# A decoder layer on one core: where the last pair's scores are put, and which engine finishes the third last pair

## The chip, the cores and the metric

One Trainium2 chip, one of its NeuronCores. The metric is the device time of one execution in microseconds. Five engines work from queues of their own and meet only at semaphores: TensorE (PE, matmuls), VectorE (DVE), ScalarE (ACT), GpSimd (POOL) and SyncE (SP, which issues the DMAs). Matmul results lie in PSUM, in eight banks; everything else lies in SBUF.

## The reference

The input x has 16 blocks of 128 tokens with 512 channels. Three parts follow each other, each with a residual: an RWKV time mix, a cross attention with 16 heads of 32 channels over a context of 128 tokens for each block, and an FFN with quantized activations and ternary weights. The change lies between the second and the third part. Cut to what matters:

```python
# cross attention, for one block
q = x @ Wq.T + bq;  k = ctx @ Wk.T + bk;  v = ctx @ Wv.T + bv      # 16 heads of 32
scores = clip(q @ k.T / sqrt(32), -50, 50)
scores = where(keep, scores, -50)
probs  = softmax(scores)
delta  = rs * ((probs @ v) @ Wo.T + bo)
delta  = (delta - mean) / sqrt(var + 1e-5) * ln_gamma + ln_beta
x = x + delta

# FFN, bitlinear(x) = quantized(layer_norm(x)) @ ternary(w).T + b
h = gelu(bitlinear(layer_norm(x), w1, b1))       # 512 -> 2048
x = x + bitlinear(h, w2, b2)                     # 2048 -> 512
```

## The kernel before, in words

The cross attention runs over eight pairs of blocks (0 to 7) in a software pipeline of four stages. In one step TensorE projects pair p (queries and keys in PFa and PFb, which are the two halves of the four banks F; values in PFa), scores and weighs pair p-1 in the four banks S, and multiplies pair p-2's result by the output weights (project_out, banks 0 and 1 of S). `run_to_last` (L1388) runs the steps; in the last one pair 7 is projected, pair 6 attends, and pair 5 is normalized, scaled, shifted and added to x. What is left (pair 7's attention, the finish of pairs 6 and 7) is done in `finish` of each engine, written out by hand and woven together with the first steps of the FFN. That weave is where the change is.

The steps of a pair r, in the names of the code: scores(r, b) for block b = 0, 1 (TensorE, L1698, 32 small matmuls into all four banks of S); clip (VectorE, L1856, from PSUM to the SBUF tile E); attend (ScalarE, L1533, the exponential in place); weigh (TensorE, L1714, weighted values and row sums into two banks of S); attended (VectorE, L1865, reciprocal and product, o); high_out (ScalarE, L1584) and low (VectorE, L1852), which split o into two halves; project_out (TensorE, L1685); copy_delta (ScalarE, L1578, frees the banks); last_stats and last_norm (VectorE) with a power on GpSimd between them; normalize_delta (ScalarE, L1590); then scale (last_gain, L1894), shift (L1898) and sum (add_last, L1902). In the loop these three are VectorE's; for pairs 6 and 7 they are GpSimd's, spread over steps 4 to 9 of the FFN (L1512 to L1523). quantize (L1908) makes one eighth of the ternary weights in each step, with two VectorE operations.

The FFN runs over the 16 blocks in a pipeline of five stages: front (VectorE and GpSimd: statistics, scale, bias pieces), turn_x (TensorE transposes) and copy_x (ScalarE); product (TensorE, 16 matmuls into all four banks F), gelu (ScalarE); center and square (ScalarE) with middle (VectorE); turn_h, copy_h; out. In the text turn_x(1), product(1), gelu(1) mean those of FFN block 1. The FFN transposes of the first two blocks use bank 3 of F, product uses all of F, and the later transposes and the out matmuls use S.

Each engine takes its queue in order. TensorE's order in finish is: project_out(6), scores(7, 0), turn_x(0), scores(7, 1), product(0), weigh(7, 0), weigh(7, 1), turn_x(1), product(1), project_out(7), turn_x(2). Since scores and project_out share the banks S, scores(7, 0) waits for copy_delta(6) (through the semaphore delta), and scores(7, 1) for the clip of block 0.

Of the kernel before, what the change touches and what calls it, by code (L numbers as in the profile page):

```python
# [25 lines left out]
ALU = mybir.AluOpType  # L26
# [3 lines left out]
B, T, C = 16, 128, 512  # L30
# [1252 lines left out]
def cross_parts(nc, a, x_out, persist, space, psum, ctx, semaphores):  # L1283
# [4 lines left out]
    def sem(name):  # L1288

        semaphores.append(ctx.enter_context(nc.semaphore("c_" + name)))  # L1290
        return semaphores[-1]
# [46 lines left out]
    shd = sb("shd", [P, 2])  # L1338
    shf = sb("shf", [P, 2])
    ident, mhalf = persist["ident"], persist["mhalf"]  # L1340
    PFa, PFb, S = psum["X0"], psum["X1"], psum["S"]

    wload = {n: sem(f"wload_{n}") for n in "qkvo"}
    wsplit_hi = sem("wsplit_hi")
# [12 lines left out]
    v_ready = sem("v_ready")  # L1357
    scores_done = sem("scores_done")
    clipped = sem("clipped")
    exps = sem("exps")  # L1360
    pv_done = sem("pv_done")
    rec_ready = sem("rec_ready")
# [124 lines left out]
    def gpsimd(pool):  # L1487
        def inverse(n):
            pool.wait_ge(var_eps, n + 1)
            pool.tensor_tensor(rsf[:, :], vef[:, :], mhalf[:, 0:2], ALU.pow).then_inc(rstd, 1)  # L1490

        def step(n, p, q, r):
            if r is not None:
                pool.wait_ge(d_var, r + 1)
                pool.tensor_tensor(rsd[:, :], ved[:, :], mhalf[:, 0:2], ALU.pow).then_inc(d_pow, 1)
            if n is not None:
                inverse(n)

        def finish(f):
            run_to_last(pool, step)  # L1500
            pool.wait_ge(q_ready, NC * PAIRS)
            pool.wait_ge(cl_ready, PAIRS)
            f["open"]()
            f["step"](0)
            step(None, None, PAIRS - 1, PAIRS - 2)
            f["step"](1)
            f["middle"](0)
            f["front"](2)
            f["step"](3)
            step(None, None, None, PAIRS - 1)  # L1510
            at = 4
            for r, t in ((PAIRS - 2, d), (PAIRS - 1, d_last)):  # L1512
                f["step"](at)
# [12 lines left out]
        return {"rstd": inverse, "run": finish}  # L1526

    def scalar(act):
# [89 lines left out]
        def finish(f):  # L1618
            last = PAIRS - 1
            run_to_last(act, step)  # L1620
            copy_delta(last - 1)
            f["copy_x"](0)
            attend(last, 0)
            attend(last, 1)
            normalize_delta(last - 1)
            f["gelu"](0)
            f["copy_x"](1)
            f["center"](0)
            f["square"](0)
            high_out(last)  # L1630
            f["gelu"](1)
            f["center"](1)
            f["square"](1)
            copy_delta(last, d_last)
            f["copy_x"](2)
            f["copy_h"](0)
            f["step"](4)
            normalize_delta(last, d_last)
            f["rest"](5)
# [4 lines left out]
    def tensor(pe):  # L1644
# [37 lines left out]
                mm = pe.matmul(ps, os_[1][:, k, T * b:T * b + T], W["o"][0][:, k, :], start=False, stop=k == NC - 1)  # L1682
            return mm

        def project_out(r):  # L1685
            if isinstance(r, int) and r == 0:
                pe.wait_ge(wsplit_lo, 4)
                pe.wait_ge(bias_lo, 2)
            pe.wait_ge(oh_ready, r + 1)
            for b in range(2):  # L1690
                add_row(S[:, b, :])
                out_high(S[:, b, :], b)
                if b == 0:
                    pe.wait_ge(ol_ready, r + 1)
                mm = out_low(S[:, b, :], b)
            mm.then_inc(out_done, 1)

        def scores(q, b):  # L1698

# [104 lines left out]
        def finish(f):  # L1804
            last = PAIRS - 1
            run_to_last(pe, step)
            project_out(last - 1)
            scores(last, 0)
            pe.wait_ge(k_ready, NC * PAIRS)
            pe.wait_ge(v_ready, PAIRS)  # L1810
            f["turn_x"](0)
            scores(last, 1)
            pe.wait_ge(ternary, PAIRS)
            f["product"](0)
            weigh(last, 0)
            weigh(last, 1)
            f["turn_x"](1)
            f["product"](1)
            project_out(last)
            pe.wait_ge(o_ready, 2 * PAIRS)  # L1820
            f["turn_x"](2)
            pe.wait_ge(delta, PAIRS)
            f["rest"](3)
# [4 lines left out]
    def vector(dve):  # L1828
# [27 lines left out]
        def clip(q, b):  # L1856

            dve.wait_ge(scores_done, 2 * q + b + 1)
            if b == 0:
                if reached(q, 1):  # L1860
                    dve.wait_ge(pv_done, 2 * q)
            dve.tensor_scalar(E[b][:, :, :, :].rearrange("p j k t -> p (j k t)"), S[:, :, :].rearrange("p j n -> p (j n)"),  # L1862
                                             upper[:, bass.ds(q * 2 + b, 1)], -LIMIT, ALU.min, ALU.max).then_inc(clipped, 1)

        def attended(q, b):  # L1865

# [61 lines left out]
            dve.tensor_scalar(ones2[:, :], wide(mhalf[:, 0:1], [P, T]), -2.0, None, ALU.mult).then_inc(bias_lo, 1)  # L1928

        def step(n, p, q, r):  # L1930
            if p is not None and reached(p, 2):
                low(p, cs, flat(ct), ch_ready, cl_ready)
                low(p, xs, PFb[:, :], xh_ready, xl_ready)
# [12 lines left out]
            if q is not None:  # L1946
# [1 line left out]
                quantize(0 if first else q + 1)  # L1948
                attended(q, 0)
                attended(q, 1)  # L1950
            if r is not None:
                last_gain(r)
            if q is not None:
                low(q, os_, o[:, :, :, :].rearrange("p k b t -> p (k b t)"), oh_ready, ol_ready)
                if first:
                    quantize(1)
            if r is not None:
                add_last(r)

        def wipe():  # L1960
# [26 lines left out]
        def rest(f):  # L1987
            dve.wait_ge(setup, 8)
            last = PAIRS - 1
            run_to_last(dve, step)  # L1990
            f["open"]()
            f["step"](0)
            clip(last, 0)
            last_stats(last - 1)
            clip(last, 1)
            last_norm(last - 1)
            f["step"](1)
            attended(last, 0)
            attended(last, 1)
            f["middle_variance"](0)  # L2000
            f["middle"](0)
            low(last, os_, o[:, :, :, :].rearrange("p k b t -> p (k b t)"), oh_ready, ol_ready)
            f["middle_scale"](0)
            f["front"](2)
            f["step"](3)
            last_stats(last, d_last)
            last_norm(last)
            f["rest"](4)
# [522 lines left out]
```

## Time and profile before

| | us |
|---|---|
| median of 3 runs (875.24 to 876.9) | 876.15 |
| the profiled execution | 875.0 |
| its span, first to last instruction | 873.2 |
| TensorE busy (matmuls) | 827.3 (95%) |
| VectorE busy | 738.1 (85%) |
| ScalarE busy | 505.0 (58%) |
| GpSimd busy | 139.1 (16%) |
| mean granted clock of TensorE | 0.98 |

How to read it: the RWKV part runs to about 440 us, the cross attention to about 700, the hand-over to about 750, and the FFN to the end. A busy share is an average over these parts; in the hand-over the engines take turns waiting for each other, so the rows of that stretch count. Times in rows are us from the start of the span. A row of a timeline has the start, the busy time, the engine, the line, the operation with its output and inputs, how many instructions are merged, and in brackets how long the engine was idle before it and what ended that.

### The profile page before, as it was taken

The numbers are of one execution on the slowest core, as the hardware profiler recorded it, in microseconds if no ns is written. First come the engines' busy times: TensorE is split into PE (matmuls) and PEld (weight loads), VectorE is DVE, ScalarE is ACT, GpSimd is POOL, SyncE is SP. The second block draws the span as 40 slices with busy tenths as digits, with TensorE's granted clock in tenths as the row PEclk, the third lists the DMA queues.
The fourth block names the chain that finished last, engine by engine and source line by source line (L and its number), as shares of the span: only waits on it lengthen the run. The fifth ranks groups of instructions, "written<-read, shape, count | busy, mean of one in ns | idle before, by whom it ended". The sixth has DMA issues, their size and how long they took to land.

```text
span 873.2 us, 23820 instructions
## 1 busy us (share of the span) xinstructions
PE 827.3 (95%) x10117; PEld 666.5 (76%) x10134; DVE 738.1 (85%) x1206; ACT 505.0 (58%) x728; POOL 139.1 (16%) x197
## 2 busy tenths in 40 slices
PE   7898999999999999999889999999999978999997
PEld 6798988888898888889777788888888845444453
DVE  5987989899898989986575689889888979999995
ACT  5566372846546374643535436435444457999995
POOL 1001020100102010100102000000000123676441
PEclk9899999999999999999879999999999989999999
DMA  8330112030211202023140340430232120242311
GB/s 256 126 110 19 44 34 90 15 110 15 69 44 50 75 14 86 15 86 108 65 170 2 146 162 8 146 144 29 115 144 97 39 98 25 87 143 98 109 67 55
DMA packets 36553, 72.41 MB, mean 83 GB/s; under 512 B 6081, under 2 KB 6977, under 8 KB 35433
## 3 DMA queue, kind: packets, MB, share of 16 engines
q1 hardware_dynamic: 35912, 68.93, 23.9%
q0 software_dynamic: 544, 2.10, 0.6%
q8 instruction: 73, 1.20, 0.5%
q14 instruction: 24, 0.19, 0.1%
HBM read 58.39 MB, written 12.58 MB: 81 GB/s over the span
## 4 chain that ended last, share of the span: by engine, by line
PE 72%; DVE 16%; issue 5%; POOL 4%; ACT 1%; DMA 1%; DVEq 0%; POOLq 0%; SPq 0%; ACTq 0%
PE P L62 11%; PE P L63 9%; PE P L64 9%; PE S L750 6%; PE S L2290 5%; PE P L2276 4%; POOL sm L378 3%; DVE xf L1026 3%; DVE E L1862 2%; PE S L636 2%; PE S L1723 2%; PE S L62 2%; PE S L63 2%; PE S L64 2%; PE S L1710 2%
## 5 line engine op out<-in xcount | busy, mean ns | idle before, releaser
L378 POOL TENSOR_TENSOR sm<-sm,mhalf 128x16 f32<-128x16 f32 x8 | 30.6, 3828 | 303.7 <-DVE sm L1121 303.7
L2290 PE MATMUL S<-wq,hqT 128*128 128x512 bf16 x255 | 59.9, 380 | 2.6 <-ACT hqT L2214 2.2
L750 PE MATMUL S<-R,K 64*64 64x32 f32 x3072 | 57.2, 223 | 2.8 <-DVE K L1072 1.7
L750 PEld LDWEIGHTS S<-R,K 64*64 64x64 f32 x3072 | 51.5, 137 | 10.4 <-issue 4.7
L2276 PE MATMUL P<-wq,xqT 128*128 128x512 bf16 x240 | 56.1, 387 | 2.3 <-ACT xqT L2192 1.2
L1862 DVE TENSOR_SCALAR E<-S,upper 128x2048 f32<-128x2048 f32 x16 | 37.6, 2349 | 24.2 <-PE S L1710 24.0
L1536 ACT ACTIVATE E<-E 128x2048 f32<-128x2048 f32 x16 | 30.6, 1913 | 45.3 <-DVE E L1862 45.3
L1868 DVE RECIPROCAL rec<-S 128x512 f32<-128x512 f32 x16 | 53.6, 3350 | 1.8 <-PE S L1725 1.8
L1026 DVE TENSOR_TENSOR xf<-P,xx 128x1024 f32<-128x1024 f32 x40 | 48.7, 1218 | 7.3 <-PE P L657 7.2
L1033 DVE TENSOR_TENSOR xf<-xf,xnT 128x1024 f32<-128x1024 f32 x40 | 49.1, 1227 | 1.1
L2276 PEld LDWEIGHTS P<-wq,xqT 128*128 128x128 bf16 x256 | 24.7, 100 | 29.3 <-issue 2.7
L2290 PEld LDWEIGHTS S<-wq,hqT 128*128 128x128 bf16 x256 | 23.2, 98 | 29.3 <-issue 3.2
L1069 DVE TENSOR_TENSOR R<-R,D 128x256 f32<-128x256 f32 x96 | 40.2, 419 | 5.2 <-PE S L750 5.1
L413 ACT ACTIVATE wch<-wch 128x512 f32<-128x512 f32 x32 | 20.1, 629 | 38.7 <-DMA wch<-in_wff 38.5
L62 PE MATMUL P<-cxl,Xqh 128*128 128x256 f32 x128 | 39.3, 307 | 3.2 <-DVE cxl L1854 1.9
L1072 DVE TENSOR_TENSOR K<-K,D 128x256 f32<-128x256 f32 x96 | 40.0, 416 | 0.0
L62 PE MATMUL P<-xkl,Wkh 128*128 128x256 f32 x128 | 38.8, 303 | 0.0
L62 PE MATMUL P<-xrl,Wrh 128*128 128x256 f32 x128 | 38.5, 301 | 0.0
L62 PE MATMUL P<-xgl,Wgh 128*128 128x256 f32 x128 | 37.5, 293 | 0.7 <-ACT V L584 0.7
L64 PE MATMUL P<-cxh,Xqh 128*128 128x256 f32 x128 | 37.1, 290 | 0.0
L62 PE MATMUL P<-ccl,Xkh 128*128 128x256 f32 x128 | 37.1, 290 | 0.0
L63 PE MATMUL P<-cxh,Xql 128*128 128x256 f32 x128 | 37.1, 290 | 0.0
(300 smaller groups left out, 2701.0 us busy)
## 6 DMA issues: line engine op xcount, KB each, us to landing
wch<-in_wff SPq DMA_DIRECT2D x32, 256.0 KB, 3.1
cwch<-in_wff SPq DMA_DIRECT2D x8, 1024.0 KB, 7.0
xt<-in_x SPq DMA_DIRECT2D x8, 512.0 KB, 4.5
y<-in_x SPq DMA_DIRECT2D x8, 512.0 KB, 3.6
out<-y SPq DMA_DIRECT2D x8, 512.0 KB, 3.3
cxt<-out SPq DMA_DIRECT2D x8, 512.0 KB, 4.1
ct<-in_ctx SPq DMA_DIRECT2D x8, 512.0 KB, 5.1
cxr<-out SPq DMA_DIRECT2D x8, 512.0 KB, 7.0
```

The lines of the kernel that those rows point to most:

```text
L62: pe.matmul(out, wh, xl, start=first, stop=False)
L63: pe.matmul(out, wl, xh, start=False, stop=False)
L64: return pe.matmul(out, wh, xh, start=False, stop=last)
L378: pool.tensor_tensor(sm[:, 2, :], sm[:, 1, :], mhalf[:, 0:2 * H], ALU.pow).then_inc(y_rstd, 1)
L750: mm = pe.matmul(ps[half_rows(side), par, b, k, :], K[head_rows(par), r % 2, at:at + HALF], right_tokens(par, g, side, i), start=True, sto ...
L1026: dve.tensor_tensor(xf[(j + 1) % 2][:, :, :].rearrange("p k t -> p (k t)"), ps[:, :], xx[:, :, :].rearrange("p k t -> p (k t)"), ALU.mult) ...
L1033: dve.tensor_tensor(eights(out), eights(out), xn_now(), ALU.add).then_inc(xf_ready, 1)
L1069: dve.tensor_tensor(right, right, wide(decay.unsqueeze(2), right.shape), ALU.mult).then_inc(R_up, 1)
L1862: dve.tensor_scalar(E[b][:, :, :, :].rearrange("p j k t -> p (j k t)"), S[:, :, :].rearrange("p j n -> p (j n)"), upper[:, bass.ds(q * 2 + ...
L1868: dve.reciprocal(rec[:, b, :], S[:, 2 * b + 1, :]).then_inc(rec_ready, 1)
L2276: pe.matmul(Hp[:, cols], xqT[t % 2][:, k, :], w1q[:, k, cols], start=k == 0, stop=False)
L2290: mm = pe.matmul(O[:, :], hqT[b % 2][:, k, :], w2q[:, k, :], start=k == 0, stop=k == NF - 1)
```

## The change

On TensorE the scores of pair 7 no longer wait for the copy of pair 6's result. Those of block 0 go into the banks 2 and 3 of F (free since the last key projection was read) and the banks 2 and 3 of S (free when attended(6, 1) has read them); they stand ahead of project_out(6). Those of block 1 go into all four banks of F, between the two halves of project_out(6). The clip of block 0 is cut in two, one for each pair of banks. After that TensorE's order is weigh(7, 0), turn_x(0), weigh(7, 1), product(0), project_out(7), turn_x(1), product(1), turn_x(2). ScalarE and VectorE are put in matching orders. The scale, shift and sum of pair 5 leave VectorE's last step and stand first in GpSimd's finish, ahead of the clearing of the FFN's bias tiles.

```diff
         # gpsimd, finish
             run_to_last(pool, step)
+            r = PAIRS - 3
+            pool.wait_ge(d_norm, 2 * (r + 1))
+            pool.tensor_tensor(d, d, wide(lng), ALU.mult).then_inc(d_affine, 1)
+            pool.wait_ge(d_affine, 2 * r + 1)
+            pool.tensor_tensor(d, d, wide(lnb), ALU.add).then_inc(d_affine, 1)
+            pool.wait_ge(d_affine, 2 * (r + 1))
+            pool.wait_ge(xr_in, 16 * (r + 1))
+            pool.tensor_tensor(xr, xr, d, ALU.add).then_inc(x2_ready, 1)
             pool.wait_ge(q_ready, NC * PAIRS)
             f["open"]()
...
         # scalar, finish
+            attend(last, 0)
             copy_delta(last - 1)
+            attend(last, 1)
             f["copy_x"](0)
-            attend(last, 0)
-            attend(last, 1)
+            f["gelu"](0)
+            f["center"](0)
+            high_out(last)
+            f["square"](0)
             normalize_delta(last - 1)
-            f["gelu"](0)
             f["copy_x"](1)
-            f["center"](0)
-            f["square"](0)
-            high_out(last)
+            copy_delta(last, d_last)
             f["gelu"](1)
             f["center"](1)
             f["square"](1)
-            copy_delta(last, d_last)
             f["copy_x"](2)
             f["copy_h"](0)
...
         # tensor
+        def last_scores_first():
+            pe.wait_ge(q_ready, NC * PAIRS)
+            pe.wait_ge(k_ready, NC * PAIRS)
+            pe.wait_ge(o_ready, 2 * (PAIRS - 1))
+            score_banks([F[:, 2, :], F[:, 3, :], S[:, 2, :], S[:, 3, :]], 0)
+        def last_scores_second():          # called between the halves of project_out
+            pe.wait_ge(v_ready, PAIRS)
+            pe.wait_ge(first_clipped, 1)
+            score_banks([F[:, j, :] for j in range(4)], 1)
         # tensor, finish
-            project_out(last - 1)
-            scores(last, 0)
-            pe.wait_ge(k_ready, NC * PAIRS)
-            pe.wait_ge(v_ready, PAIRS)
+            last_scores_first()
+            project_out(last - 1, last_scores_second)
+            pe.wait_ge(delta, last)
+            weigh(last, 0)
             f["turn_x"](0)
-            scores(last, 1)
+            weigh(last, 1)
             pe.wait_ge(ternary, PAIRS)
             f["product"](0)
-            weigh(last, 0)
-            weigh(last, 1)
+            project_out(last)
             f["turn_x"](1)
             f["product"](1)
-            project_out(last)
...
         # vector, last step of the loop
-            if r is not None:
+            if r is not None and not ending:
                 last_gain(r)
...
-            if r is not None:
+            if ending:
+                clip_last_first()          # two halves: F[:, 2:4], then S[:, 2:4]
+            elif r is not None:
                 add_last(r)
         # vector, finish
             f["open"]()
+            clip_last_second()
             f["step"](0)
-            clip(last, 0)
+            attended(last, 0)
+            attended(last, 1)
             last_stats(last - 1)
-            clip(last, 1)
+            low(last, ...)
             last_norm(last - 1)
             f["step"](1)
-            attended(last, 0)
-            attended(last, 1)
             f["middle_variance"](0)
             f["middle"](0)
-            low(last, ...)
             f["middle_scale"](0)
```

## Rows read from the trace of the kernel before

**Rows 1.** Chain of waits (start, us, engine, output, line), pieces between 716 and 750.
```profile
716.53 3.37 DVE rec L1868
...
749.89 0.50 DVE fxm L2349
```

**Rows 2.** Timeline of TensorE between 695 and 740 us.
```profile
695.79 0.40 PE L1660 MATMUL S<-bias,ones 128*128 128x512 f32 x1
...
703.11 1.17 PE L1710 MATMUL S<-Q,Kx 32*128 32x128 f32 x32 [1.21 <-ACT d L1582]
...
709.16 5.11 PE L2276 MATMUL P<-wq,xqT 128*128 128x512 bf16 x15 [0.33 <-issue]
...
725.82 0.50 PE L1660 MATMUL S<-bias,ones 128*128 128x512 f32 x1 [2.29 <-ACT coh L1588]
...
732.59 1.08 PE L1682 MATMUL S<-Xoh,col 128*128 128x512 f32 x4
...
735.94 3.40 PE L2276 MATMUL P<-wq,xqT 128*128 128x512 bf16 x15
```

**Rows 3.** Busy time by stretch: PE, PEld, DVE, ACT, POOL, clock, DMA share, GB/s.
```profile
705.00:710.00 5.00, 2.92 (x34) 2.22 (x36) 4.45 (x8) 2.44 (x3) 0.72 (x1) 0.58 0.42 138
...
760.00:780.00 20.00, 19.78 (x132) 9.47 (x132) 19.05 (x41) 19.35 (x24) 16.20 (x22) 1.00 0.30 106
```

**Rows 4.** Timeline of VectorE between 680 and 707 us.
```profile
682.36 1.28 DVE L1911 TENSOR_SCALAR below<-cwch,bounds 128x2048 bf16<-128x2048 f32 x1
683.67 2.35 DVE L1913 SCALAR_TENSOR_TENSOR wq<-cwch,bounds,below 128x2048 bf16<-128x2048 f32 x1
...
694.24 1.21 DVE L1896 TENSOR_TENSOR d<-d,lng 128x1024 f32<-128x1024 f32 x1
...
699.27 0.68 DVE L2317 BATCH_NORM_STATS2 fst<-fxt 128x6 f32<-128x512 f32 x1
...
704.34 2.35 DVE L1862 TENSOR_SCALAR E<-S,upper 128x2048 f32<-128x2048 f32 x1 [1.65 <-PE S L1710]
```

**Rows 5.** Timeline of ScalarE between 680 and 736 us.
```profile
680.22 1.52 ACT L1593 ACTIVATE d<-d,shd,rsd 128x512 f32<-128x512 f32 x2 [1.07 <-DVE shd L1892]
...
714.62 1.28 ACT L2186 ACT_TABLE_LOAD   x1
...
724.71 1.06 ACT L1588 ACTIVATE coh<-o 128x1024 fp32r<-128x1024 f32 x1 [1.10 <-DVE o L1873]
725.67 1.95 ACT L2186 ACTIVATE g<-P,s 128x2048 f32<-128x2048 f32 x1
...
730.01 1.91 ACT L2220 ACTIVATE sq<-gc 128x2048 bf16<-128x2048 f32 x1
...
734.82 0.60 ACT L2191 ACTIVATE xqT<-S 128x512 bf16<-128x512 int16 x1
```

**Rows 6.** Timeline of ScalarE at the start of the kernel.
```profile
0.74 1.28 ACT L615 ACT_TABLE_LOAD   x1 [0.74 <-PEq L2524]
7.25 1.52 ACT L615 ACTIVATE xt<-xt,shift_r,rsf 128x512 f32<-128x512 f32 x2 [5.22 <-DVE shift_r L993]
```

**Rows 7.** Timeline of GpSimd between 700 and 755 us.
```profile
703.62 0.21 POOL L2140 CAST pieces<-pres 128x12 bf16<-128x12 f32 x1
...
725.34 1.28 POOL L2153 TENSOR_TENSOR xb<-fxr,b 128x512 f32<-128x512 f32 x1
...
751.47 3.35 POOL L1515 TENSOR_TENSOR d<-d,lng 128x1024 f32<-128x1024 f32 x1
```

**Rows 8.** Timeline of GpSimd between 415 and 472 us.
```profile
415.90 2.90 POOL L378 TENSOR_TENSOR sm<-sm,mhalf 128x16 f32<-128x16 f32 x1 [43.65 <-DVE sm L1121]
...
467.37 4.87 POOL L378 TENSOR_TENSOR sm<-sm,mhalf 128x16 f32<-128x16 f32 x1 [47.90 <-DVE sm L1121]
```

**Rows 9.** Timeline of VectorE at 467 us.
```profile
467.20 2.29 DVE L1835 TENSOR_TENSOR Xol<-E,Xoh 128x2048 fp32r<-128x2048 f32 x1
```

**Rows 10.** One line's instructions: duration ns min/median/max, first and last start, form.
```profile
L2323 DVE TENSOR_SCALAR fxt<-fxt,fmv x16: 475/478/781, 700.3 to 842.4; 128x512 f32<-128x512 f32 x16
```

More of the change, by code:

```diff
@@ L1340, in cross_parts @@
     ident, mhalf = persist["ident"], persist["mhalf"]
-    PFa, PFb, S = psum["X0"], psum["X1"], psum["S"]
+    PFa, PFb, F, S = psum["X0"], psum["X1"], psum["F"], psum["S"]
     wload = {n: sem(f"wload_{n}") for n in "qkvo"}
@@ L1359, in cross_parts @@
     clipped = sem("clipped")
+    first_clipped = sem("first_clipped")
     exps = sem("exps")
@@ L1500, in finish @@
             run_to_last(pool, step)
+            r = PAIRS - 3
+            pool.wait_ge(d_norm, 2 * (r + 1))
+            pool.tensor_tensor(d[:, :, :], d[:, :, :], wide(lng[:, :].unsqueeze(1), [P, 2, C]), ALU.mult).then_inc(d_affine, 1)
+            pool.wait_ge(d_affine, 2 * r + 1)
+            pool.tensor_tensor(d[:, :, :], d[:, :, :], wide(lnb[:, :].unsqueeze(1), [P, 2, C]), ALU.add).then_inc(d_affine, 1)
+            pool.wait_ge(d_affine, 2 * (r + 1))
+            pool.wait_ge(xr_in, 16 * (r + 1))
+            pool.tensor_tensor(xr[:, :, :], xr[:, :, :], d[:, :, :], ALU.add).then_inc(x2_ready, 1)
             pool.wait_ge(q_ready, NC * PAIRS)
@@ L1683, in out_low, with project_out @@
             return mm
-        def project_out(r):
+        def project_out(r, between=None):
             if isinstance(r, int) and r == 0:
@@ L1695, in project_out, with score_banks @@
                 mm = out_low(S[:, b, :], b)
+                if b == 0 and between is not None:
+                    between()
             mm.then_inc(out_done, 1)
+        def score_banks(banks, b):
+            for k in range(NC):
+                for j in range(4):
+                    rows = slice(XD * j, XD * j + XD)
+                    mm = pe.matmul(banks[j][:, T * k:T * k + T], K[rows, k, T * b:T * b + T], Q[rows, k, T * b:T * b + T],
+                                   start=True, stop=True)
+            mm.then_inc(scores_done, 1)
+        def last_scores_first():
[7 more added lines that the diff above has]
+            score_banks([F[:, j, :] for j in range(4)], 1)
         def scores(q, b):
@@ L1863, in clip, with clip_last_first, clip_last_second @@
                                              upper[:, bass.ds(q * 2 + b, 1)], -LIMIT, ALU.min, ALU.max).then_inc(clipped, 1)
+        def clip_last_first():
+            q = PAIRS - 1
+            dve.wait_ge(scores_done, 2 * q + 1)
+            dve.wait_ge(pv_done, 2 * q)
+            dve.tensor_scalar(E[0][:, 0:2, :, :].rearrange("p j k t -> p (j k t)"), F[:, 2:4, :].rearrange("p j n -> p (j n)"),
+                              upper[:, 2 * q:2 * q + 1], -LIMIT, ALU.min, ALU.max).then_inc(first_clipped, 1)
+            dve.tensor_scalar(E[0][:, 2:4, :, :].rearrange("p j k t -> p (j k t)"), S[:, 2:4, :].rearrange("p j n -> p (j n)"),
+                              upper[:, 2 * q:2 * q + 1], -LIMIT, ALU.min, ALU.max).then_inc(clipped, 1)
+        def clip_last_second():
+            q = PAIRS - 1
+            dve.wait_ge(scores_done, 2 * q + 2)
+            dve.tensor_scalar(E[1][:, :, :, :].rearrange("p j k t -> p (j k t)"), F[:, :, :].rearrange("p j n -> p (j n)"),
+                              upper[:, 2 * q + 1:2 * q + 2], -LIMIT, ALU.min, ALU.max).then_inc(clipped, 1)
         def attended(q, b):
@@ L1930, in step @@
         def step(n, p, q, r):
+            ending = isinstance(r, int) and r == PAIRS - 3
             if p is not None and reached(p, 2):
@@ L1991, in rest @@
             f["open"]()
+            clip_last_second()
             f["step"](0)
-            clip(last, 0)
+            attended(last, 0)
+            attended(last, 1)
             last_stats(last - 1)
-            clip(last, 1)
+            low(last, os_, o[:, :, :, :].rearrange("p k b t -> p (k b t)"), oh_ready, ol_ready)
             last_norm(last - 1)
             f["step"](1)
-            attended(last, 0)
-            attended(last, 1)
             f["middle_variance"](0)
             f["middle"](0)
-            low(last, os_, o[:, :, :, :].rearrange("p k b t -> p (k b t)"), oh_ready, ol_ready)
             f["middle_scale"](0)
```

## The prediction

> **What bounds the kernel now.** I read the page first (span, busy shares, granted clock), then the chain of waits around the change, then the timelines of TensorE, VectorE, ScalarE and GpSimd from 680 to 750 us. The change touches only the hand-over from cross attention to FFN. In the chain, the part from the first reciprocal of the last pair at 716.53 to the scaling of an FFN row block at 749.89 belongs mostly to VectorE [rows 1]: the reader is to see that VectorE's queue, not TensorE's, sets the time there. From 760 on TensorE is busy 19.78 of 20 us at full clock [rows 3], so whatever moves the start of that stretch moves the end of the kernel by the same amount. The row to follow is therefore TensorE's third FFN product, product(2), which starts at 735.94 [rows 2]. It needs copy_x(2), which ScalarE starts at 734.82 [rows 5]; that stands behind copy_delta(7), the copy of the last result, whose last matmul began at 732.59 and took 1.08 [rows 2].
>
> **The change, part by part.**
>
> *What leaves VectorE.* Three 128x1024 operations of pair 5 (scale, shift, sum), the first 1.21 us [rows 4], 3.6 us together. Beside this, the idle before the clip at 704.34 (1.65 us, [rows 4]) can go, because the scores no longer wait for copy_delta(6). TensorE's idle of 1.21 us before those scores [rows 2] goes too.
>
> *What GpSimd gets.* The same three operations, first in its finish. It may start when ScalarE has normalized pair 5: 680.22 plus 1.52, so 681.75 [rows 5]. No row shows the 128x1024 form by itself: 128x512 took 1.28, the 128x1024 form in the FFN 3.35 [rows 7]. Twice 1.28 is 2.56, and part of 1.28 is fixed, so I take 2.4, with 3.35 as the upper end. GpSimd's next work (clearing the bias tiles) moves from 686 to about 692; the nine bias DMAs that SP issues behind it still land before product(0), so I price that at nothing; a late product(0) would be the cost if not.
>
> *What these three collide with.* VectorE does two 2048-wide SBUF operations in just this stretch, the comparison at 682.36 and the ternary weights at 683.67 [rows 4]. Do they share something with GpSimd? A GpSimd power took 2.90 alone and 4.87 when it began at 467.37 [rows 8], 0.17 us into a VectorE subtraction with two SBUF inputs that lasted until 469.49 [rows 9]: the 1.97 us more are its remaining 2.1 us. The other way round, the tensor-by-scalar row of the FFN takes 0.475 normally and up to 0.781 [rows 10]. So each can hold up the other. That a two-input VectorE operation is also held up by GpSimd no row shows; its price lies between 0 and one GpSimd operation.
> The Trainium skill, "SBUF — State Buffer", section "SBUF: two separate sides", states the rule: VectorE and GpSimd share a port pair as an exclusive lock, taken by whoever comes first and held for the instruction, and a VectorE operation needs it in a two-port mode or with two SBUF inputs. The rows agree for the cases they show; by that rule both VectorE operations wait, and without it only the first.
> I take both, since the two-input form is the one that blocked GpSimd at 467. Then: first GpSimd operation 681.8 to 684.2; the comparison starts at 684.2 and ends at 685.5; the second GpSimd operation, already waiting, runs to 687.9; the ternary operation starts at 687.8 instead of 683.67, 4.1 late. Attended(6,1), which ended just before 694.24 [rows 4], ends at about 698.2. Price for one operation blocked alone: 1.8 instead of 4.1.
>
> *The new order up to gelu(0).* TensorE is done with the values of pair 7 at 695.8 [rows 2] and now waits for attended(6,1), because the first scores go into its banks: to 698.2. (With 1.8 instead of 4.1, attended is at 696.0 and the wait is 0.2.) Behind the waiting scores stand project_out(6) and everything else on TensorE. Scores 1.1, then project_out(6), which took from 695.79 to 701.90 (6.1; the end is 703.11 less the idle of 1.21, [rows 2]), with the second scores (1.1) between its halves: end at 706.5. The copy of the result took 1.2, so weigh(7,0) starts at 707.7; a weighing takes 1.9 (product(0) ended at 714.6, and the reciprocal that waits for weigh(7,0) began at 716.53, [rows 1, 2]). The second scores end at 703.4; the clip takes 2.35 to 705.8, and only then front(0) begins. It took 4.56 from its start at 699.27 to the last bias piece at 703.83 [rows 4, 7], so the pieces are there at 710.4, turn_x(0) ends at 710.6, weigh(7,1) (1.9) at 712.5, and product(0) at full clock (3.4 and 0.3 for the bias rows) at 716.2. So gelu(0) starts at about 716.3. Before, it was the load of the activation table at 714.62 plus 1.28, 715.9 [rows 5]. I leave the load out of the new path: at the kernel's start the load was done at 2.02 and its activation came at 7.25, after 5.22 us of waiting [rows 6], so a load doesn't wait for its operation's semaphore; if it does, 1.3 more. All the new order thus buys at gelu(0) is eaten by the later front(0) and by the collision.
>
> *From gelu(0) to product(2).* Here the order turns against the kernel. Before, product(1) stood ahead of project_out(7) on TensorE, and gelu(1) ran at 725.67 [rows 5]. Now project_out(7) stands ahead of turn_x(1) and product(1), and it needs high_out(7), which ScalarE does after gelu(0) and center(0): 4.34 (from 725.67 to 730.01, the same pair of operations on block 1) and 1.06 for high_out [rows 5]: 716.3 + 5.4 = 721.7. TensorE idles 5 us and then needs what project_out(7) took after its idle of 2.29, from 725.82 to 733.67, 7.85 [rows 2]: 729.6. Transposes 0.4, copy_x(1) 1.1 (734.82 to 735.94, [rows 2, 5]), product(1) 3.7: gelu(1) at 734.8, 9.1 later than before. ScalarE then does center(1) and square(1), 6.35 in all (to 731.92 and 0.1 for the read of the sum, [rows 5]), ahead of copy_x(2): 741.1; 1.1 more and product(2) starts at 742.2 against 735.94: **6.3 later**.
>
> *The clock.* TensorE idles some 5 us before that product (turn_h(0) ends near 736.5). Before, in 705 to 710, after its two idle spells, the granted clock was 0.58 [rows 3], between the levels of 1.2 and 2.4 GHz, and product(0) took 5.11 instead of 3.40 [rows 2]. I add the same 1.7 once; none if the clock holds, and another 1.7 if product(0) also meets it.
>
> Sum: 6.3 + 1.7 = 8.0. The VectorE work taken away is not on the path any more, so it gives nothing back; front(2) and front(3) wait for nothing new. The profiled execution took 875.0 (span 873.2 and 1.8 around it), 1.15 below the median of 876.15; I add the 8.0 to the median: **884.2**.
>
> **The rivals.** (1) *No collision, or only the first operation held up*: attended(6,1) comes at 696.0 at the latest, and 2.3 of the 8.0 go: 881.9. For it: no row shows a two-input VectorE operation waiting for GpSimd. (2) *Faster, because VectorE stays the bound*: the chain is VectorE's from 716.53 to 749.89 [rows 1], and 3.6 us leave its queue. If the ScalarE and TensorE queues had room, the end would come 3.6 earlier, 872.5. It decides at gelu(0): product(2) would hold its old place only if gelu(0) began about 6.3 before 716.3, at 710.0, and by the order above the pieces of front(0) alone come at 710.4. (3) *About the same*: no collision (-2.3), no clock loss in product(2) (-1.7), and project_out(7) at full clock (6.1 instead of 7.85): 2.2 over, 878.4, and a little luck would take it within 0.2%. (4) *Later still*: GpSimd at 3.35 each (two of them on the path, +1.9) and a half-clock product(0) (+1.7): 887.8. The change may also miss its aim without harm: that is (3).
>
> **How the numbers follow.** Chances: my forecast 0.50, (1) 0.30, (4) 0.08, (3) 0.06, (2) 0.06. What can be told from no change here is about 0.2%, 1.75 us. Forecast, (1) and (4) are slower; of (3) I count nearly all as the same. So slower 0.88, same 0.06, faster 0.06. The range reaches from between (3) and (1) nearly to (4): 879.3 to 887.3; what lies outside are (2), (3) and half of (4).
>
> **What would show it.** GpSimd's three operations from 681.8 to about 692, and the ternary operation starting near 687.8, not 683.7; if it starts near 685.5, (1). TensorE idle about 2.4 us before the first scores. Gelu(0) near 716, its table load long before. TensorE idle about 5 us before project_out(7), released by high_out(7); gelu(1) near 735; product(2) near 742, waiting for ScalarE's copy_x(2), with a granted clock under 1.0. I am wrong if gelu(1) starts before 728 or if product(2) is not held by ScalarE.

## The result and the profile after

The changed kernel takes 888.56 us (median of 4, 887.52 to 889.23) against 875.69 us for the kernel before beside it: ratio 1.0147, 95% interval 1.0127 to 1.0167. It is 12.9 us slower, where 8.0 were forecast; the time lies 1.3 us over the upper end of the range. Its profiled execution took 888.93 us, its span 887.1, its mean granted clock 0.977.

Executions differ before they reach anything that the change touches: the second clip of pair 6 begins at 680.10 us in the profile of before and at 681.47 in that of after, behind the same instructions. Of 13.9 us between the two spans, 1.4 are therefore not the change's. Below, "in before's time" means a start of after less 1.37.

VectorE of after, the rows that answer to [rows 4] (start, us, engine, line, operation, idle before it and its end):

```profile
681.47 2.35 DVE L1890 TENSOR_SCALAR E<-S,upper 128x2048 f32<-128x2048 f32 x1
683.73 2.94 DVE L1954 TENSOR_SCALAR below<-cwch,bounds 128x2048 bf16<-128x2048 f32 x1
686.71 4.37 DVE L1956 SCALAR_TENSOR_TENSOR wq<-cwch,bounds,below 128x2048 bf16<-128x2048 f32 x1
691.00 3.34 DVE L1911 RECIPROCAL rec<-S 128x512 f32<-128x512 f32 x1
...
698.43 0.69 DVE L1916 TENSOR_TENSOR o<-S,rec 128x512 f32<-128x512 f32 x1
```

GpSimd of after in the same stretch:

```profile
683.18 2.41 POOL L1504 TENSOR_TENSOR d<-d,lng 128x1024 f32<-128x1024 f32 x1 [2.09 <-ACT d L1602]
685.67 3.25 POOL L1506 TENSOR_TENSOR d<-d,lnb 128x1024 f32<-128x1024 f32 x1
689.00 4.32 POOL L1509 TENSOR_TENSOR cxr<-cxr,d 128x1024 f32<-128x1024 f32 x1
```

The reader is to see two engines taking turns. `below` (the comparison) took 1.28 and `wq` (the ternary weights) 2.35 before [rows 4]; now each also holds the wait for the GpSimd operation that is running, and GpSimd's second and third operations hold the wait for `below` and `wq`. Read as ends: 685.59 GpSimd, 686.67 VectorE, 688.92 GpSimd, 691.08 VectorE, 693.32 GpSimd. The clip before and the reciprocal behind, which read PSUM, keep their 2.35 and 3.34 us, though 0.6 us of the clip and 2.2 us of the reciprocal lie beside the same GpSimd operations.

TensorE of after, the rows that answer to [rows 2]:

```profile
699.27 0.38 PE L1713 MATMUL P<-Q,Kx 32*128 32x128 f32 x2 [1.95 <-DVE o L1916]
...
700.68 0.79 PE L1669 MATMUL S<-bias,ones 128*128 128x512 f32 x1
701.27 0.63 PE L1686 MATMUL S<-Xol,coh 128*128 128x512 f32 x1
...
705.12 1.17 PE L1713 MATMUL P<-Q,Kx 32*128 32x128 f32 x32
706.22 0.50 PE L1669 MATMUL S<-bias,ones 128*128 128x512 f32 x1
706.55 0.39 PE L1686 MATMUL S<-Xol,coh 128*128 128x512 f32 x1
...
708.41 1.07 PE L1691 MATMUL S<-Xoh,col 128*128 128x512 f32 x4
...
715.28 3.63 PE L2321 MATMUL P<-wq,xqT 128*128 128x512 bf16 x16
...
724.62 0.80 PE L1669 MATMUL S<-bias,ones 128*128 128x512 f32 x1 [5.38 <-ACT coh L1597]
...
732.59 1.07 PE L1691 MATMUL S<-Xoh,col 128*128 128x512 f32 x4
...
734.97 3.61 PE L2321 MATMUL P<-wq,xqT 128*128 128x512 bf16 x16 [1.01 <-ACT xqT L2237]
...
746.12 6.10 PE L2321 MATMUL P<-wq,xqT 128*128 128x512 bf16 x16 [5.93 <-ACT xqT L2237]
```

and its granted clock by stretch (columns as in [rows 3]):

```profile
700.00:705.00 5.00, 5.00 (x29) 3.73 (x24) 3.88 (x6) 2.24 (x3) 0.00 (x0) 0.66 0.35 112
705.00:710.00 5.00, 4.48 (x46) 3.34 (x45) 3.56 (x6) 1.29 (x2) 0.20 (x1) 1.00 0.00 0
...
725.00:730.00 5.00, 5.00 (x13) 3.84 (x13) 4.75 (x16) 2.87 (x4) 1.71 (x5) 0.50 0.00 0
745.00:750.00 5.00, 3.88 (x10) 1.40 (x11) 4.78 (x15) 2.74 (x5) 1.80 (x2) 0.50 0.01 3
```

Three longer waits of TensorE (1.95, 5.38 and 5.93 us), and behind each a stretch at half clock: a share of 0.50 is the level of 1.2 GHz. The same f32 row of 128x512 takes 0.63 us in the first half of project_out(6) and 0.39 in the second.

ScalarE of after, the rows that answer to [rows 5]:

```profile
714.36 1.28 ACT L2231 ACT_TABLE_LOAD   x1
719.29 1.97 ACT L2231 ACTIVATE g<-P,s 128x2048 f32<-128x2048 f32 x1 [3.65 <-PE P L2324]
...
723.52 1.04 ACT L1597 ACTIVATE coh<-o 128x1024 fp32r<-128x1024 f32 x1
...
738.96 1.97 ACT L2231 ACTIVATE g<-P,s 128x2048 f32<-128x2048 f32 x1 [3.22 <-PE P L2324]
...
745.23 0.58 ACT L2236 ACTIVATE xqT<-S 128x512 bf16<-128x512 int16 x1
```

The table load is over 3.65 us before gelu(0) needs it. From gelu(0) to gelu(1) 19.67 us pass; before it was 9.8, and product(1) now waits behind project_out(7).

### The profile page after: what moved, and what is told of

Read it like the earlier page. It is cut to its first block, busy times and chain, and to the rows that moved or that the text cites. A ratio compares the mean times of both kernels' runs of the same rounds, so it can differ in the third digit from the quotient of the medians.

```text
span 887.1 us, 23839 instructions
## 1 busy us (share of the span) xinstructions
PE 833.7 (94%) x10134; PEld 667.9 (75%) x10134; DVE 738.9 (83%) x1204; ACT 504.2 (57%) x728; POOL 149.1 (17%) x200
## 4 chain that ended last, share of the span: by engine, by line
PE 73%; DVE 15%; issue 5%; POOL 3%; ACT 3%; DMA 0%; DVEq 0%; POOLq 0%; ACTq 0%
PE P L62 10%; PE P L63 9%; PE P L64 9%; PE S L750 6%; PE S L2335 5%; PE P L2321 5%; DVE xf L1026 3%; DVE E L1890 3%; POOL sm L378 3%; PE S L636 2%; PE S L1686 2%; PE S L1687 2%; PE S L62 2%; PE S L63 2%; PE S L64 2%
## 5 line engine op out<-in xcount | busy, mean ns | idle before, releaser
L2321 PE MATMUL P<-wq,xqT 128*128 128x512 bf16 x256 | 60.4, 391 | 6.9 <-ACT xqT L2237 6.9
L2335 PE MATMUL S<-wq,hqT 128*128 128x512 bf16 x256 | 61.8, 388 | 2.6 <-ACT hqT L2259 2.0
L750 PE MATMUL S<-R,K 64*64 64x32 f32 x3072 | 57.5, 223 | 2.6 <-DVE K L1072 1.8
L1890 DVE TENSOR_SCALAR E<-S,upper 128x2048 f32<-128x2048 f32 x14 | 32.9, 2350 | 21.9 <-PE S L1740 21.7
L413 ACT ACTIVATE wch<-wch 128x512 f32<-128x512 f32 x32 | 20.1, 629 | 36.1 <-DMA wch<-in_wff 36.1
L2404 DVE TENSOR_REDUCE s<-gc 128x1 f32<-128x2048 f32 x16 | 36.3, 2271 | 4.1 <-ACT gc L2248 4.0
L2231 ACT ACTIVATE g<-P,s 128x2048 f32<-128x2048 f32 x16 | 31.4, 1965 | 11.8 <-PE P L2324 11.7
```

Of the source, the lines that this page charges most:

```text
L750: mm = pe.matmul(ps[half_rows(side), par, b, k, :], K[head_rows(par), r % 2, at:at + HALF], right_tokens(par, g, side, i), start=True, sto ...
L2321: pe.matmul(Hp[:, cols], xqT[t % 2][:, k, :], w1q[:, k, cols], start=k == 0, stop=False)
L2335: mm = pe.matmul(O[:, :], hqT[b % 2][:, k, :], w2q[:, k, :], start=k == 0, stop=k == NF - 1)
```

## The experiments

Theory A: the GpSimd operations hold up VectorE (the collision). Theory C: TensorE's lower clock level is a cost of its own, for each of its longer waits. Theory D: the order, project_out(7) ahead of product(1), puts 9 us of TensorE work between the first two gelus. "Over before" is the difference of medians against the kernel before as it ran beside the same set. The last five columns are from the profiles, in us from the start of the second clip of pair 6: where o(6,1), the result of attended(6,1), and three later steps start, and where the span ends. The end leaves out what differs ahead of the clip, but it is one execution each.

| run | median | over before | ratio, 95% interval | o(6,1) starts | gelu(0) | gelu(1) | product(2) | end |
|---|---|---|---|---|---|---|---|---|
| before | | 0 | | 13.5 | 35.8 | 45.6 | 55.8 | 193.1 |
| after | 888.56 | 12.9 | 1.0147 (1.0127, 1.0167) | 17.0 | 37.8 | 57.5 | 64.6 | 205.6 |
| old_early | 880.62 | 5.3 | 1.0058 (1.0039, 1.0077) | 17.0 | 41.8 | 51.5 | 61.6 | 199.1 |
| old_late | 875.24 | -0.1 | 1.0004 (0.9994, 1.0015) | 13.5 | 35.2 | 44.5 | 54.5 | 192.1 |
| new_late | 883.54 | 8.2 | 1.0078 (1.0051, 1.0106) | 13.5 | 34.2 | 53.8 | 60.9 | 201.8 |
| new_vector | 886.13 | 10.8 | 1.0114 (1.0096, 1.0132) | 13.5 | 35.0 | 54.3 | 61.5 | 202.3 |
| fill_out | 884.18 | 8.1 | 1.0091 (1.0074, 1.0108) | 17.0 | 37.8 | 54.7 | 61.8 | 202.6 |
| fill_product | 885.57 | 9.4 | 1.0117 (1.0101, 1.0134) | 17.0 | 37.9 | 57.5 | 64.6 | 202.0 |
| fill_both | 883.17 | 8.0 | 1.0093 (1.0077, 1.011) | 17.0 | 37.8 | 54.7 | 63.1 | 200.5 |
| fill_fit | 881.12 | 4.8 | 1.0059 (1.0041, 1.0076) | 17.0 | 37.8 | 54.7 | 61.9 | 199.2 |
| new_order | 884.51 | 8.4 | 1.0106 (1.0089, 1.0123) | 17.0 | 37.8 | 52.4 | 60.0 | 198.6 |
| new_order_late | 878.18 | 3.0 | 1.0044 (1.0022, 1.0066) | 13.5 | 34.2 | 48.9 | 56.4 | 195.1 |
| undo_order | 877.68 | 1.3 | 1.0017 (1.0005, 1.0029) | 17.0 | 36.2 | 46.5 | 55.4 | 192.7 |
| undo_order_late | 873.97 | -2.4 | 0.9970 (0.9951, 0.9990) | 13.5 | 34.2 | 43.9 | 53.1 | 191.5 |
| best_early | 873.94 | -1.3 | 0.9986 (0.9975, 0.9996) | 16.9 | 34.9 | 44.8 | 53.2 | 190.4 |
| best_late | 870.71 | -5.4 | 0.9943 (0.9924, 0.9963) | 13.5 | 31.4 | 41.3 | 49.7 | 186.8 |

### The collision by itself

old_early is the kernel before with the three operations taken from VectorE's last step and put first in GpSimd's finish, as in the change:

```diff
             run_to_last(pool, step)
+            pool.wait_ge(d_norm, 2 * (r + 1))
+            pool.tensor_tensor(d, d, wide(lng), ALU.mult).then_inc(d_affine, 1)
...
```

> The kernel before with one part of the change alone: the gain, shift and sum of pair 5 go to GpSimd, first in its list of last work; scores, order and all else as before. Theory A (the collision): GpSimd's three operations lie beside the two ternary operations of VectorE, which are held up again (`below` about 2.9 us where before has 1.28, `wq` about 4.4 where it has 2.35), so attended(6,1), project_out(6) and all behind start up to 3.7 us late, and the 3.6 us that VectorE is spared come too late to give it back: 878 to 882 us against 875.7. Rival B (the work that VectorE gives up pays for the collision, or more): 872.5 to 876.

old_late, and new_late in the changed kernel, add one line, so that GpSimd starts when VectorE's last ternary operation is done:

```diff
+            pool.wait_ge(ternary, PAIRS)
             pool.wait_ge(d_norm, 2 * (r + 1))
```

> As the run above, but GpSimd begins its three operations only once the last ternary operation is done (it waits for the count of `ternary`). Theory A: `below` and `wq` are back at 1.28 and 2.35 us, VectorE is spared 3.6 us of work and nothing is late: 873.5 to 876.5 us. Rival (the three operations cost on GpSimd wherever they stand, by its own queue or by the late store of that pair): 878 or more, as in the run above.

> The changed kernel with GpSimd's three operations held until the last ternary operation is done; the early scores and the new order stay. Theory A: `wq` ends 3.7 us sooner, and 3 to 4 us of the change's 12.9 go: 884.5 to 886 us. The rest (8 to 9 us) would then belong to the new order of the last pair: project_out(7) ahead of product(1), and TensorE at its lower clock level. Rival (the collision is covered, the order does it all): 888 to 889. Rival (the collision does it all): 877 or less.

new_vector gives the three operations back to VectorE in the changed kernel:

```diff
-            if r is not None and not ending:
+            if r is not None:
                 last_gain(r)
...
             if ending:
                 clip_last_first()
-            elif r is not None:
+            if r is not None:
                 add_last(r)
```

> The changed kernel with gain, shift and sum of pair 5 back on VectorE (the gain ahead of low(6), shift and sum behind the first clip of the last pair), so that the early scores and the new order stand alone. Theory A: no collision, but 3.6 us of VectorE's time in front of low(6) and the second clip: 885.5 to 887.5 us, still 10 us or more over the kernel before. Rival (what the change loses, it loses on GpSimd): within 2 us of the kernel before, 874 to 878.

VectorE and then TensorE in old_early:

```profile
682.63 2.94 DVE L1919 TENSOR_SCALAR below<-cwch,bounds 128x2048 bf16<-128x2048 f32 x1
685.61 4.37 DVE L1921 SCALAR_TENSOR_TENSOR wq<-cwch,bounds,below 128x2048 bf16<-128x2048 f32 x1
```

```profile
699.18 0.79 PE L1668 MATMUL S<-bias,ones 128*128 128x512 f32 x1 [2.96 <-ACT coh L1596]
699.77 0.63 PE L1685 MATMUL S<-Xol,coh 128*128 128x512 f32 x1
...
709.36 1.17 PE L1718 MATMUL S<-Q,Kx 32*128 32x128 f32 x32 [1.21 <-ACT d L1590]
```

VectorE in old_late, and GpSimd, held until the ternary operation is done:

```profile
682.30 1.28 DVE L1920 TENSOR_SCALAR below<-cwch,bounds 128x2048 bf16<-128x2048 f32 x1
683.61 2.35 DVE L1922 SCALAR_TENSOR_TENSOR wq<-cwch,bounds,below 128x2048 bf16<-128x2048 f32 x1
...
686.05 2.39 POOL L1504 TENSOR_TENSOR d<-d,lng 128x1024 f32<-128x1024 f32 x1 [6.38 <-DVE wq L1922]
688.52 2.38 POOL L1506 TENSOR_TENSOR d<-d,lnb 128x1024 f32<-128x1024 f32 x1
690.98 2.40 POOL L1509 TENSOR_TENSOR cxr<-cxr,d 128x1024 f32<-128x1024 f32 x1
```

Theory A holds. Early, the operations cost 5.3 us in the old order; late, the medians show nothing, with all three at 2.38 to 2.40 us and `below` and `wq` at 1.28 and 2.35. In the new order early against late is 12.9 against 8.2 by the medians, 205.6 against 201.8 by the ends. The direct delay at o(6,1) is 3.4 us (16.97 against 13.53). In old_early the rest is TensorE's: it waits 2.96 us for project_out(6), begins it at half clock (0.63 a row), and takes 8.97 us for it (699.18 to 709.36 less 1.21) where before took 6.1. new_late came out a little lower than expected. new_vector shows that without GpSimd the new order still loses 10.8 us, so the collision isn't the main loss. How much the work taken from VectorE is worth stays uncertain: in the old order nothing by the medians and 1.0 us by the ends (old_late, 192.1 against 193.1), between 0.6 us (product(2) in the two profiles) and 2.6 us (the medians, with new_late's executions 6 us apart) in the new one.

### The clock by itself

These fill TensorE's idle time with matmuls whose result is overwritten; the computation and its order are those of the changed kernel.

```diff
             f["product"](0)
+            pe.wait_ge(o_ready, 2 * last + 1)
+            for k in range(20):
+                pe.matmul(S[:, 1, :], W["o"][1][:, k % NC, 0:P], W["o"][0][:, k % NC, :], start=True, stop=True)
             project_out(last)
...
         # FFN step, behind turn_h(0)
+            if b == 0:
+                for k in range(24):
+                    pe.matmul(O[:, :], w2q[:, k % NF, 0:P], w2q[:, k % NF, :], start=True, stop=True)
             if t is not None:
                 product(t)
```

fill_out has the first, fill_product the second, fill_both has both, and fill_fit both with 16 in place of 24.

> The changed kernel with 20 idle matmuls (128x512, into the second of the score banks, which project_out(7) overwrites) between product(0) and project_out(7), where TensorE of the changed kernel is idle for 5.38 us and then starts project_out(7) at half clock (128x512 in 0.43 us instead of 0.23). Nothing else changes; the result of the idle matmuls is overwritten. Theory C (the lower clock level is a term of its own): project_out(7) takes about 7.3 us instead of 9.05 and everything behind it stands 1.5 us sooner: 886.5 to 887.5 us against 888.6. Rival (nothing waits for project_out(7), or the clock falls all the same): 888 to 889.5.

> The changed kernel with 24 idle matmuls (128x512, into the bank of `O`, which out(0) overwrites) between turn_h(0) and product(2), where TensorE is idle for 5.93 us and product(2) then takes 6.10 us instead of 3.61. Theory C: product(2) is at full clock and ends 2.5 us sooner; it lies on the chain through gelu(2), so 885.5 to 887 us against 888.6. Rival (the loop behind it takes up the 2.5 us anyway, or its own cold spell comes at another place): 888 to 889.5.

> The changed kernel with both fillings, the 20 idle matmuls ahead of project_out(7) and the 24 ahead of product(2), so that TensorE does not fall to its lower clock level at either place; all else as in the changed kernel. Theory C (the two cold stretches are separate terms): the two gains, 4.4 and 3.0 us when made alone, add up for the most part: 881 to 883 us, and that is within 1 to 2 us of what the prediction had without its clock term too small. Rival (one cold stretch is only moved by the other's filling): 884 to 886.

> The changed kernel with both fillings, 20 idle matmuls ahead of project_out(7) and 16 (instead of 24) ahead of product(2): in the run with 24 these ended 1.4 us after the operand of product(2) was there. Theory C (two separate cold stretches): 1 to 1.5 us less than the 883.2 of that run, 881 to 882.5. Rival (what the second filling gives is not the clock's): 883 to 885.

TensorE in fill_out (the idle matmuls, project_out(7), then the first of the two rows that the trace has of product(2)), and in fill_fit (product(2)):

```profile
718.91 4.85 PE L1847 MATMUL S<-Xoh,Xol 128*128 128x512 f32 x20
724.36 0.50 PE L1669 MATMUL S<-bias,ones 128*128 128x512 f32 x1 [0.60 <-ACT coh L1597]
724.70 0.39 PE L1686 MATMUL S<-Xol,coh 128*128 128x512 f32 x1
...
729.51 1.07 PE L1691 MATMUL S<-Xoh,col 128*128 128x512 f32 x4
...
743.03 4.00 PE L2324 MATMUL P<-wq,xqT 128*128 128x512 bf16 x9 [3.75 <-ACT xqT L2240]
```

```profile
740.84 3.62 PE L2347 MATMUL S<-wq 128*128 128x512 bf16 x15
744.76 3.61 PE L2324 MATMUL P<-wq,xqT 128*128 128x512 bf16 x16 [0.31 <-ACT xqT L2240]
```

Theory C holds. In fill_out project_out(7) goes at 0.39 a row, and gelu(1) comes 2.8 us sooner (54.7 against 57.5). The end comes 3.0 us sooner and the median is 4.4 lower, both more than the 1.1 to 2.1 us that I had expected. product(2) of fill_out still starts slow behind its 3.75 us of waiting. fill_product takes product(2) to 3.61 us. fill_both overran: product(2) stood behind the idle matmuls and started 1.4 us after copy_x(2) had its operand ready, and the median came just over the expected range. fill_fit, cut to fit, brings product(2) 1.3 us sooner and the loss to 4.8 us.

Between the changed kernel and fill_fit nothing was changed but these idle matmuls. What that gives back is 5.3 us by the rows (2.8 in project_out(7), 2.5 in product(2)), 6.4 by the ends (205.6 against 199.2), where the last 1.1 lie at the end of the span, and 8.1 by the medians; fill_fit's profiled execution was the slowest of its eight. So 5 to 8 of the 12.9 us hang on TensorE's clock in these two places. That doesn't add to the order's share below; the order makes the waits, and the clock makes them dearer.

### The order by itself

new_order and new_order_late put product(1) back ahead of project_out(7), with front(1) and copy_x(1) moved to match; the first has GpSimd's operations early, the second late.

```diff
             f["product"](0)
-            project_out(last)
             f["turn_x"](1)
             f["product"](1)
+            project_out(last)
```

> The changed kernel with one thing of its order undone: product(1) goes ahead of project_out(7) on TensorE again, and with it front(1) ahead of attended(7,0) on VectorE and GpSimd and copy_x(1) behind gelu(0) on ScalarE. Early scores and GpSimd's early operations stay. Theory D (what the order costs is project_out(7) between gelu(0) and gelu(1)): gelu(1) starts 5 us or more sooner, the 8 us that the order is worth with any placing of the GpSimd operations goes for the most part, and 877 to 881 us are left, the collision's 5 us among them. Rival (the early scores, not the order behind them, are what costs 8 us): 886 to 889.

> The changed kernel with product(1) back ahead of project_out(7) (as in the run of that order alone) and GpSimd's three operations held until the last ternary operation is done: the early scores stand alone, without the collision and without the new order. If collision, order and clock are all that the change loses: within 2 us of the kernel before, 873.5 to 878 us. If the early scores cost by themselves (VectorE does front(0) and front(1) later, or the first clip is split in two): 879 to 882.

ScalarE in new_order, between copy_delta(7) and gelu(1):

```profile
735.39 1.02 ACT L1591 ACTIVATE d_last<-S 128x1024 f32<-128x1024 f32 x1 [3.88 <-PE S L1691]
736.32 1.96 ACT L2231 ACTIVATE g<-P,s 128x2048 f32<-128x2048 f32 x1
```

Both missed, because the edit was half of the order: product(1) was done at 729.2, but ScalarE had copy_delta(7) ahead of gelu(1), so gelu(1) still waited for project_out(7). undo_order and undo_order_late mend that:

```diff
-            copy_delta(last, d_last)
             f["gelu"](1)
             f["center"](1)
             f["square"](1)
+            copy_delta(last, d_last)
```

> As the run with product(1) back ahead of project_out(7) (884.5 us), and ScalarE does gelu(1), center(1) and square(1) ahead of copy_delta(7) again, as the kernel before has them. In the run without this, gelu(1) waited 3.91 us for project_out(7) behind copy_delta(7), 7 us in all after product(1) was done. Theory D (the new order is what puts project_out(7) on the path, on two engines): gelu(1) starts about 7 us sooner, product(2) about 5 us, and 877 to 880.5 us are left, which is the collision's share. Rival (gelu(1) sooner only moves the wait to VectorE, which has front(2) and the third front still to do): 883 to 885.

> The same with GpSimd's three operations held until the last ternary operation is done: of the change only the early scores and the shorter work of VectorE are left. Theory D with theory A: 872 to 875.5 us, at or under the kernel before. If the early scores cost by themselves: 877 or more.

ScalarE in undo_order:

```profile
729.16 1.97 ACT L2231 ACTIVATE g<-P,s 128x2048 f32<-128x2048 f32 x1 [0.20 <-PE P L2324]
...
735.44 1.01 ACT L1591 ACTIVATE d_last<-S 128x1024 f32<-128x1024 f32 x1
```

Theory D holds once product(1) stands first on both engines: 12.9 goes to 1.3 with the operations early, 8.2 to -2.4 with them late. This part of the order costs 10.6 to 11.6 us, and the collision 3.7 on top (1.3 against -2.4). The rest of the new order, ahead of product(1), is still in these two runs. The early scores cost nothing; together with that rest and the shorter work of VectorE they bring 2.4 us, and which of the three brings it was not tried.

### A version faster than both

best_late keeps the early scores, holds GpSimd's operations until `ternary`, and orders the rest anew. On VectorE front(0) goes between the clips and front(1) ahead of attended(7,0). The later steps of VectorE and the queues of ScalarE and GpSimd are put in matching orders, which are not printed here. On TensorE:

```diff
             last_scores_first()
             project_out(last - 1, last_scores_second)
+            pe.wait_ge(clipped, 2 * PAIRS)
+            f["turn_x"](0)
             pe.wait_ge(delta, last)
             weigh(last, 0)
-            f["turn_x"](0)
-            weigh(last, 1)
             pe.wait_ge(ternary, PAIRS)
             f["product"](0)
-            project_out(last)
+            weigh(last, 1)
             f["turn_x"](1)
             f["product"](1)
+            project_out(last)
```

> The early scores of the change, with GpSimd's three operations held until the last ternary operation is done, and another order behind them: VectorE does front(0) between the two clips and front(1) ahead of attended(7,0); TensorE does turn_x(0) ahead of weigh(7,0), product(0) between weigh(7,0) and weigh(7,1), and product(1) ahead of project_out(7); copy_x(1) and the later fronts follow. By the two theories together (no collision; no project_out(7) between the first two gelus) gelu(0) and gelu(1) start sooner than in the kernel before: 868 to 872 us against 875.4. If the gain is only what is undone, 874 to 877; if early scores cost by themselves, 880 or more.

best_early is the same without the wait for `ternary`.

> The best version so far (870.7 us), with GpSimd's three operations placed first again, as the change has them, beside the last ternary operations. Theory A: `below` and `wq` take 2.9 and 4.4 us again, gelu(0) starts 3.7 us later or a little more, 874.5 to 877 us. Rival (in this order something else hides it): 871 to 872.

TensorE and its clock in best_late:

```profile
717.57 3.40 PE L2327 MATMUL P<-wq,xqT 128*128 128x512 bf16 x15 [1.22 <-ACT xqT L2243]
...
722.38 0.50 PE L1671 MATMUL S<-bias,ones 128*128 128x512 f32 x1 [1.08 <-ACT coh L1599]
...
732.08 3.40 PE L2327 MATMUL P<-wq,xqT 128*128 128x512 bf16 x15
```

```profile
700.00:710.00 10.00, 9.09 (x101) 6.47 (x102) 9.60 (x23) 4.86 (x5) 2.87 (x8) 1.00 0.52 158
710.00:720.00 10.00, 8.48 (x76) 4.04 (x77) 9.75 (x14) 7.46 (x9) 2.20 (x7) 1.00 0.18 58
720.00:730.00 10.00, 8.12 (x40) 5.34 (x38) 9.57 (x23) 9.90 (x12) 4.82 (x9) 1.00 0.18 50
```

870.71 us is 5.4 under the kernel before (ratio 0.9943, 0.9924 to 0.9963): no long wait of TensorE is left in the hand-over, the clock stays at 1.00, and product(2) starts 6.1 us sooner than before (49.7 against 55.8). With the operations early most of it is lost: 1.3 us are left, and the collision costs 4.1 by the medians, 3.6 by the ends. best_early at 873.94 came 0.6 us under its expected range.

## Why the prediction was right in sign and short in size

**The collision: right in its turns and their size, short by the clock behind it.** GpSimd began at 683.18 (681.8 in before's time, as said); the turns were the ones written down, and `wq` really started work at 688.92. Its end is 3.7 us late where the prediction had 4.1, because an operation that was held ends a little sooner behind its release than its length alone would say: `below` 1.08 us behind GpSimd's first operation (alone 1.28), GpSimd's second 2.25 behind `below` (2.4), `wq` 2.16 behind that (2.35). The open question, whether a two-input operation is held up too, is answered: yes, and rival (1), which stood on the doubt, is out. The Trainium skill, "SBUF — State Buffer", section "SBUF: two separate sides", has the rule of the exclusive lock; the trace agrees for both VectorE operations (2.94 and 4.37 us against 1.28 and 2.35). What the prediction did not price is the clock behind the wait that the collision causes on TensorE. By its prices the collision was worth 2.3 us at gelu(0), the step by which rival (1) comes sooner; without the collision (new_late) gelu(0) comes 3.6 us sooner, 34.2 against 37.8.

**GpSimd's price, the cover of its own queue, the table load: right.** 2.4 us each, the bias tiles later without harm, the load of the activation table ahead of gelu(0)'s wait.

**The relief of VectorE, priced at nothing: not far off.** In the old order it is worth 0 to 1.0 us (old_late); in the new order it may be worth 0.6 to 2.6 us, which works against the miss.

**The way to gelu(0): 1.6 us short.** Said 716.3, came at 717.9 in before's time. The wait ahead of the first scores was 1.95 (said 2.4), but project_out(6) was priced at the 6.1 us it took at full clock. Its first half took 4.44 (700.68 to 705.12) and its second 3.26 (706.22 to 709.48): 1.2 us for the clock. That is the first of the terms that failed. Another 0.2 is a misreading: the prediction's 3.40 for a product is a row of 15 matmuls, and all 16 take 3.61 to 3.63.

**The order: right in mechanism, 1.2 us short.** High_out(7) after center(0), project_out(7) behind it after 5.38 us of idle time (said 5), product(1) behind that: all as written. But project_out(7) took 9.04 us (724.62 to the end of its last rows at 733.66), not 7.85. The 7.85 was taken from rows behind a wait of 2.29 [rows 2], which already held a stretch at half clock that the prediction didn't see. In the kernel before, the first row below is at half clock and the second at full:

```profile
726.48 0.63 PE L1678 MATMUL S<-Xoh,coh 128*128 128x512 f32 x1
...
730.74 0.39 PE L1677 MATMUL S<-Xol,coh 128*128 128x512 f32 x1
```

In fill_out, at full clock throughout, it takes 6.22 (724.36 to 730.58). Behind a wait of 5 more of it is slow. So gelu(1) came 2.8 us later than said (737.6 against 734.8 in before's time), and product(2) 2.6 (744.8 against 742.2), released by copy_x(2) as said.

**The clock: the step that was mis-sized.** The prediction added 1.7 us once, for product(2). The runs show three places in the hand-over: 1.2 us in project_out(6); 2.8 in project_out(7), of which 1.6 stood unseen in its price; and 2.5 in product(2) (6.10, against 3.61 for all 16 matmuls in fill_product). That is 3.2 us more than the prediction had. What lies behind passes the delay on whole, as said: from gelu(4) to gelu(15) 96.0 us in after and 96.1 in before. In the profiles product(2) ends at 750.85 in before's time, 11.5 us behind its end in before (739.34), where 8.0 were forecast: 3.5 of the miss stand there, 3.2 of them the clock. From the last gelu to the end of the span the profile of after has 20.1 us and that of before 19.0, with the clock at 0.75 between 875 and 880: 1.1 more. That is 4.6, against a miss of 4.5 between the spans (13.9 less 1.4 less 8.0) and 4.9 between the medians. Why the end is slow in some profiles (after, new_late, new_vector, fill_out, undo_order_late) and not in others was not tried.

**The rivals.** (4) came nearest, 887.8, but by prices that were not the real ones: GpSimd took 2.4 and not 3.35, and product(0) ran at full clock, 3.63. (2) is out for this order: VectorE is idle in front of its second clip, of low(7) and of the next block's maximum (2.23, 2.12 and 3.52 us). (3) needed that there be no collision and no clock loss, and both came. The forecast named each new wait, with 2.4, 5 and 5 us, but gave a clock term to the last alone and none to the other two.

## What to carry to other kernels

Before work goes to GpSimd, look at what VectorE does in that stretch: beside `below` and `wq` the two engines took turns, and all that stood behind was late; here one wait for the last of those made the same three operations free. Not every VectorE operation on SBUF takes part: in the changed kernel a reduction of 128x2048 took 2.28 us (729.48), and the GpSimd operation that began beside it at 731.12 took 1.29, as alone. When an order is changed, price each new wait of TensorE twice, once for its length and once for the matmuls behind it at the lower level, and look at every engine's queue for the same order: undoing it on TensorE without ScalarE gave back less than half of what the order costs. Idle matmuls ahead of a burst are a quick experiment on what a wait costs through the clock.

## What was not expected of the hardware

- The clock fell behind short waits too, and not always behind the same one: after 1.95 us of idle time in the changed kernel (0.66 granted in 700 to 705); after 2.17 us ahead of turn_x(1) in undo_order, where product(1) then took 6.05 us, but not after the same 2.17 us in new_order, where it took 3.61. Waits of 1.22 and 1.08 us in best_late left it at 1.00.
- A delay of 3.4 us at o(6,1) cost 5.4 us by the medians in the old order (old_early against old_late), since it made TensorE wait; in the order of best_late it cost 4.1, in that of undo_order 3.7. By the ends it is 7.0, 3.6 and 1.2, the last with a slow end in undo_order_late alone.
- Before the second clip of pair 6, where every kernel here runs the same instructions, the profiled executions already differ by 4.8 us (679.1 in fill_product to 683.9 in new_order, both on the same chip), so stages were compared from that clip on.
